# Loads of the experts' weights issued one stage later, 7 scatters moved from the second stage to the third, and another order of fetches in the last stage

## The chip, the cores and the metric

The kernel runs on the 8 cores of one Trainium2 chip. Every core works on one of the 8 sequences of 1024 tokens and has all the weights; the cores exchange nothing. The metric is the device time of the slowest core in microseconds (us). Engines: PE multiplies matrices, DVE and ACT work element by element, POOL (GpSimd) issues the indirect DMAs, SP issues plain DMAs.

## The reference

For a core x is 1024 x 128, and all of it is float32:

```python
xn = layernorm(x)
# s: a state space layer (Mamba 2), run forward and backward over the sequence
s = (mamba2(xn, forward) + reversed(mamba2(reversed(xn), backward))) * 0.5
#   in it: in-projection, causal convolution of 4 taps, silu, scan with exp(dt * A), gate silu(z),
#   y * rsqrt(mean(y * y) + 1e-5) * norm_w, out-projection
# g: a mixture of 160 experts, 8 for each token, and a shared one
probs = sigmoid(xn @ router_w.T + expert_bias)
top_w, top_idx = top_k(probs, 8);  top_w = top_w / (sum(top_w) + 1e-9) * 2.5
routed = sum over the 8 chosen e of  top_w[e] * (silu(xn @ w_gate[e].T) @ w_down[e].T)
shared = silu(xn @ w_gate_shared.T) @ w_down_shared.T
out = x + s * silu(routed + shared)
```

w_gate and w_down have 160 x 64 x 128 numbers each: 5.24 MB, which lie in SBUF as 128 x 10240.

## The kernel before, in words

The program is a row of six stages, each a `nc.Block()` with a program for every engine. At the end of a stage all engines meet: none starts the next stage before the last has finished its part.

1. `route` (L128): layer norm, router, the 8 best experts of each token, and for each pair (token, choice) a slot in a buffer in DRAM, `token_slots`. SP fills the buffer with zeros in 18 DMAs of 512 KB (L193); POOL waits until the slots are known (`slots_done`) and the first 15 of the 18 have landed (`zeroed`), and then begins to scatter.
2. `prepare` (L454): tables for the state space layer (DVE), the sums of |w_gate| over four chunks on ACT (L617), each of which waits for its chunk (`staged_loaded`), from these one power of two as a scale (DVE, PE, L598 to L601), and the first four of eight pieces in which w_gate is split into two float16 parts (`split_high` L444 on ACT, `split_low` L450 on DVE).
3. `run_ssm` with the first of four steps of the state space layer, and the other four pieces of the split.
4. `run_experts`: SP loads groups of 512 slots, PE, ACT and DVE compute them, POOL stores them. It starts when all 64 scatters have landed, and needs w_down (`wd`).
5. `run_ssm` with the other three steps; POOL fetches the experts' results of tiles 0 to 5 (a tile is 128 tokens) and adds those of 0 to 3.
6. `write_out` (L1338): POOL fetches tiles 6 and 7, 8 rows each (k = 0 to 7), and computes `rms` (L1374); DVE adds the rows of tiles 4 to 7 in order (L1402) and finishes each tile (L1407, L1409). POOL's fetch k of tile 7 waits until DVE has added row k of tile 6 (`summed`, L1368).

There are 64 scatters (L95), one for each of 8 tiles and 8 choices, all from POOL. After each comes a `pause` (L85): a memset of 256 columns that POOL waits for. `m.scatter_cuts` (L1488) divides them over the stages: (2, 24) puts 2 in stage 1, 22 in stage 2 and 40 in stage 3.

The weights are loaded by SP, each in four DMAs of 1.31 MB: w_gate into `gate_stage` at the end of stage 1 (L203), w_down into `wd` at the end of stage 2 (L509). Nothing that a planner decides is in the program: the order of each engine's instructions is that of the code.

Of the kernel before, what the change touches and what calls it, by code (L numbers as in the profile page):

```python
# [33 lines left out]
NE, INTER, TOP = 160, 64, 8  # L34
# [28 lines left out]
NCH = 4  # L63
CH = NE * INTER // NCH
# [63 lines left out]
def route(nc, m):  # L128

    with ExitStack() as ctx:  # L130
# [29 lines left out]
        n, k = TILES * NE, TILES * DM  # L160
# [23 lines left out]
        @block.sync  # L184
        def _(sp):
            for h in range(NBLK):
                sp.dma_start(half(x_sb, h), half(m.dram.x_tiles, h)).then_inc(x_loaded[h], 16)

            def zero_slots(n, sem):
                part = m.dram.slots[ZGROUPS * GS * n:ZGROUPS * GS * (n + 1), :].rearrange("(p r) d -> p (r d)", p=P)  # L190
                zeros = m.zero[:].bitcast(F16)
                width = 2 * ZERO
                sp.dma_start(part.rearrange("p (n d) -> p n d", d=width),  # L193
                             zeros.unsqueeze(1).broadcast_to([P, ZGROUPS * GROUP * 2 * DM // width, width])
                             ).then_inc(sem, 16)

            sp.wait_ge(S["zero_ready"], 1)
            for n in range(ZFIRST):
                zero_slots(n, m.zeroed)
            for n in range(ZFIRST, ZCHUNKS):  # L200
                zero_slots(n, m.more_zeroed)
            for c in range(NCH):
                sp.dma_start(m.gate_stage[:, c * CH:(c + 1) * CH], m.dram.w_experts[0][:, c * CH:(c + 1) * CH]  # L203
                             ).then_inc(m.staged_loaded[c], 16)

        @block.gpsimd
        def _(pool):
            G = nc.gpsimd
# [225 lines left out]
def chunk(t, c):  # L434
    return t[:, c * CH:(c + 1) * CH]


def piece(t, c):
    return t[:, c * CH // 2:(c + 1) * CH // 2]


def split_high(nc, m, i, act):

    nc.scalar.activation(piece(m.wg_hi, i), piece(m.gate_stage, i), ACT.Copy, scale=m.up[:, 0:1]).then_inc(m.high_done, 1)  # L444
# [9 lines left out]
def prepare(nc, m):  # L454

    with ExitStack() as ctx:  # L456
# [41 lines left out]
        @block.sync  # L498
        def _(sp):

            sp.wait_ge(S["parts_done"], 1)
            for d in range(2):
                sp.dma_start(m.dram.decay_scratch[d].rearrange("k b t -> b k t"), part[HB * d:HB * (d + 1)]
                             ).then_inc(S["parts_stored"], 16)
            sp.wait_ge(S["parts_stored"], 32)
            sp.dma_start(m.decay_parts[:], m.dram.decay_scratch.rearrange("d k (h b) t -> (d k h) (b t)", h=NH)
                         ).then_inc(m.parts_loaded, 16)
            for c in range(NCH):
                sp.dma_start(chunk(m.wd, c), chunk(m.dram.w_experts[1], c)).then_inc(m.down_loaded, 16)  # L509

        @block.gpsimd
        def _(pool):
# [825 lines left out]
def write_out(nc, m):  # L1338

    with ExitStack() as ctx:  # L1340
        def sem(name):
            return ctx.enter_context(nc.semaphore("wo_" + name))

        def sb(name, shape, dt=F32):
            return ctx.enter_context(nc.sbuf_tensor("wo_" + name, shape, dt))

        x_sb, both, gate, res = (sb(n, [P, TILES, DM]) for n in ("x_res", "both", "gate", "res"))
        mean_eps, rms = sb("mean_eps", [P, 2 * TILES]), sb("rms", [P, 2 * TILES])
        names = "x_loaded eps_done rms_done summed gate_done forward_done both_done gated_done res_done stored"
        S = {n: sem(n) for n in names.split()}  # L1350
        block = ctx.enter_context(nc.Block())
        LATE = range(TILES_BESIDE, TILES)

        @block.sync
        def _(sp):
            sp.dma_start(x_sb[:], m.dram.x_tiles).then_inc(S["x_loaded"], 16)
            for j in range(TILES):
                sp.wait_ge(S["res_done"], j + 1)
                sp.dma_start(m.dram.out_tiles[:, j, :], res[:, j, :]).then_inc(S["stored"], 16)
            sp.wait_ge(S["stored"], 16 * TILES)  # L1360

        @block.gpsimd
        def _(pool):
            G = nc.gpsimd
            for j in LATE:
                for k in range(TOP):
                    if j > LATE[0]:
                        pool.wait_ge(S["summed"], TOP * (j - 1 - TILES_ADDED) + k + 1)  # L1368
                    fetch(nc, m, TOP * j + k, m.landed[k])
                    if j == LATE[0] and k == 0:  # L1370
                        G.tensor_tensor(mean_eps[:], m.mean_sq[:].rearrange("p d n -> p (d n)"),  # L1371
                                        m.eps[:].broadcast_to([P, 2 * TILES]), ALU.add).then_inc(S["eps_done"], 1)
                        pool.wait_ge(S["eps_done"], 1)
                        G.tensor_tensor(rms[:], mean_eps[:], m.minus_half[:], ALU.pow).then_inc(S["rms_done"], 1)  # L1374
                    elif j == LATE[0]:
                        pause(nc, m, pool)

        @block.scalar
        def _(act):
            act.wait_ge(m.added, TOP * TILES_ADDED)  # L1380
            for j in range(TILES_ADDED):
                nc.scalar.activation(gate[:, j, :], m.moe[:, j, :], ACT.Silu).then_inc(S["gate_done"], 1)
            act.wait_ge(S["rms_done"], 1)
            for j in range(TILES):
                nc.scalar.activation(both[:, j, :], m.out[:, 0, j, :], ACT.Copy, scale=rms[:, j:j + 1]  # L1385
                                     ).then_inc(S["forward_done"], 1)
            for j in range(TILES_ADDED, TILES):
                act.wait_ge(S["summed"], TOP * (j - TILES_ADDED + 1))
                nc.scalar.activation(gate[:, j, :], m.moe[:, j, :], ACT.Silu).then_inc(S["gate_done"], 1)  # L1389

        @block.vector
        def _(dve):
            V = nc.vector

            def add_row(j, k):
                n, done = TOP * j + k, TOP * (j - TILES_ADDED) + k
                if j < TILES_BESIDE:
                    dve.wait_ge(m.gathered[j], 16 * TOP)
                else:
                    dve.wait_ge(m.landed[k], 16 * (j - TILES_BESIDE + 1))  # L1400
                need(dve, S["summed"], done)
                V.scalar_tensor_tensor(m.moe[:, j, :], m.fetched[:, n, :], m.pick_w[:, n:n + 1], m.moe[:, j, :],  # L1402
                                       ALU.mult, ALU.add).then_inc(S["summed"], 1)

            def finish(j):
                dve.wait_ge(S["gate_done"], j + 1)
                V.tensor_tensor(both[:, j, :], both[:, j, :], gate[:, j, :], ALU.mult).then_inc(S["gated_done"], 1)  # L1407
                dve.wait_ge(S["gated_done"], j + 1)
                V.tensor_tensor(res[:, j, :], both[:, j, :], x_sb[:, j, :], ALU.add).then_inc(S["res_done"], 1)  # L1409

            dve.wait_ge(S["rms_done"], 1)
            for j in range(TILES):
                dve.wait_ge(S["forward_done"], j + 1)  # L1413
                V.scalar_tensor_tensor(both[:, j, :], m.out[:, 1, j, :], rms[:, TILES + j:TILES + j + 1], both[:, j, :],  # L1414
                                       ALU.mult, ALU.add).then_inc(S["both_done"], 1)
            dve.wait_ge(S["both_done"], TILES)
            dve.wait_ge(S["x_loaded"], 16)
            for j in range(TILES_ADDED):
                finish(j)
            for j in range(TILES_ADDED, TILES):  # L1420
                for k in range(TOP):
                    add_row(j, k)
                finish(j)


def build(nc, ins, outs):
    m, d = Memory(), Memory()
# [16 lines left out]
    with ExitStack() as ctx:  # L1444
# [40 lines left out]
        m.gathered = [sem(f"gathered{j}") for j in range(TILES_BESIDE)]  # L1485

        m.landed = [sem(f"landed{n}") for n in range(TOP)]
        m.scatter_cuts = (2, 24)  # L1488

        with ExitStack() as early:  # L1490

# [18 lines left out]
        def split(j, part, eng):  # L1510

            if j < 0:
                part(nc, m, PIECES + j, eng)
# [3 lines left out]
        with ExitStack() as first:  # L1517
            for step in range(FIRST_STEPS):
                m.conv_out[step] = [first.enter_context(nc.sbuf_tensor(f"conv_out{step}{d}", [P, CONVS // 2, SS], F32))
                                    for d in range(2)]  # L1520
            run_ssm(nc, m, 0, FIRST_STEPS, True, lambda pool: scatter(nc, m, pool, m.scatter_cuts[1], SCATTERS),
                    lambda sp: None, lambda j, dve: split(j, split_low, dve), lambda j, act: split(j, split_high, act))
        with ExitStack() as late:
            for step in range(FIRST_STEPS, NSS):
                m.conv_out[step] = [late.enter_context(nc.sbuf_tensor(f"conv_out{step}{d}", [P, CONVS // 2, SS], F32))
# [61 lines left out]
```

## Time and profile before

| | us |
|---|---|
| median of 3 runs (376.71 to 378.69) | 378.62 |
| the profiled execution, its own time | 380.69 |
| span of its slowest core, core 3 | 379.0 |
| spans of the other seven cores | 368.9 to 374.7 |
| POOL busy | 205.5 (54%) |
| DVE busy | 241.9 (64%) |
| PE busy | 197.4 (52%) |
| ACT busy | 149.4 (39%) |

The profile shows one execution, on its slowest core. The execution's own time is 1.7 us over the span, which runs from the first to the last instruction. No engine is busy for more than two thirds of the span. As all engines meet at each stage's end, a busy share over the whole span says little: a stage lasts as long as its last engine.

### The profile page before, as it was taken

To read this page: it belongs to the slowest core of one execution; us is meant where nothing else is said; L and a number is where in the kernel's file an instruction comes from. 1 tells how busy PE (TensorE), PEld (TensorE's weight loads), DVE (VectorE), ACT (ScalarE), POOL (GpSimd) and SP (SyncE) were. 2 spreads that over 40 slices of the span, in tenths; PEclk is the share of its full clock that TensorE was granted. 3 is DMA by queue.
4 is the path that set the end of the run, shared out by engine and by line. 5 is a ranking of instruction groups with operands and counts; after the bars stand their busy time and mean duration, and the time that the engine had idled before them with its cause. 6 is when DMAs were issued, how large, how long until landed. Compare 5 with 4: busy or idle time off the path is not lost. (4 is left out here: it accounts for less than half of the span.)

```text
span 379.0 us, 5411 instructions; the slowest of 8 cores (368.9 to 379.0 us)
## 1 busy us (share of the span) xinstructions
PE 197.4 (52%) x1481; PEld 162.8 (43%) x1481; DVE 241.9 (64%) x757; ACT 149.4 (39%) x366; POOL 205.5 (54%) x300
## 2 busy tenths in 40 slices
PE   0753031402459750038879687947877998840000
PEld 0641000401238630037768586936765886730000
DVE  3598248710897520019999999734988999730862
ACT  1510048701753410005355354623647787722100
POOL 3500338884888888701222222325885788885843
PEclk9986556555557955558999999995997999995555
DMA  7999993693001111144465554631110111112211
GB/s 198 308 336 287 276 306 118 198 324 143 28 35 42 43 42 42 42 136 147 142 204 160 181 177 157 205 121 25 46 42 21 45 35 43 42 42 63 75 44 42
DMA packets 34358, 46.98 MB, mean 124 GB/s; under 512 B 5172, under 2 KB 24500, under 8 KB 33300
## 3 DMA queue, kind: packets, MB, share of 16 engines
q1 hardware_dynamic: 25924, 29.73, 26.6%
q0 software_dynamic: 6256, 15.48, 12.9%
q10 hardware_dynamic: 2144, 1.37, 1.5%
q8 instruction: 15, 0.25, 0.3%
q14 instruction: 19, 0.16, 0.2%
HBM read 25.24 MB, written 21.32 MB: 123 GB/s over the span
## 5 line engine op out<-in xcount | busy, mean ns | idle before, releaser
L95 POOL DMA_INDIRECT token_slots<-x_parts,slot x64 | 68.3, 1067 | 56.1 <-issue 29.0
L102 POOL DMA_INDIRECT gate_stage<-token_slots,slot x64 | 61.7, 963 | 28.6 <-SPq L745 6.8
L1195 POOL DMA_DIRECT2D token_slots<-gate_stage x27 | 20.4, 755 | 71.2 <-ACT gate_stage L1278 71.2
L1295 DVE COPY gate_stage<-ex_xt_ps 128x1024 f16<-128x1024 f16 x29 | 19.8, 682 | 33.8 <-PE ex_xt_ps L1216 33.5
L1271 ACT ACTIVATE gate_stage<-ex_up_ps,gate_back 128x512 f32<-128x512 f32 x28 | 19.3, 690 | 49.6 <-PE ex_up_ps L1240 49.6
L1247 PE MATMUL ex_y_ps<-wd,gate_stage 128*128 x216 | 30.8, 286 | 11.8 <-DVE gate_stage L1311 11.5
L697 PE MATMUL s_u_ps<-xt,w_in 128*128 128x259 f32 x48 | 19.4, 543 | 27.9 <-PEq L456 19.0
L1216 PE MATMUL ex_xt_ps<-ident,gate_stage 128*128 128x128 f16 x232 | 18.6, 225 | 28.0 <-DMA gate_stage<-token_slots 28.0
L1311 DVE SCALAR_TENSOR_TENSOR gate_stage<-place,bound,gate_stage 128x128 f32<-128x128 f32 x108 | 30.6, 343 | 3.7 <-ACT gate_stage L1271 3.7
L1247 PEld LDWEIGHTS ex_y_ps<-wd,gate_stage 128*128 128x128 f32 x216 | 26.2, 191 | 14.9 <-issue 14.5
L1216 PEld LDWEIGHTS ex_xt_ps<-ident,gate_stage 128*128 128x128 f16 x232 | 16.0, 101 | 29.6 <-issue 28.2
L88 POOL MEMSET rest<- 128x256 f32 x87 | 28.3, 326 | 0.1
L1026 DVE TENSOR_TENSOR_SCAN s_reach<-s_decay_ps,ident 128x512 f32<-128x512 f32 x16 | 19.4, 1213 | 9.5 <-PE s_decay_ps L839 8.9
L697 PEld LDWEIGHTS s_u_ps<-xt,w_in 128*128 128x128 f32 x48 | 11.0, 256 | 33.0 <-issue 21.8
L1278 ACT ACTIVATE gate_stage<-ex_y_ps 128x512 f32<-128x512 f32 x27 | 16.2, 600 | 20.9 <-PE ex_y_ps L1247 20.9
L1238 PE MATMUL ex_up_ps<-gate_stage,wg 128*128 128x128 f16 x112 | 22.3, 225 | 0.2 <-issue 0.2
L1240 PE MATMUL ex_up_ps<-gate_stage,wg 128*128 128x128 f16 x112 | 22.3, 225 | 0.0
L1239 PE MATMUL ex_up_ps<-gate_stage,wg 128*128 128x128 f16 x112 | 22.0, 222 | 0.0
L722 DVE SCALAR_TENSOR_TENSOR s_conv_sums<-s_u_ps,conv_w,s_conv_sums 128x256 f32<-128x256 f32 x24 | 10.1, 477 | 18.3 <-ACT s_conv_sums L709 18.0
L1300 DVE SCALAR_TENSOR_TENSOR gate_stage<-code,picked 128x160 f32<-128x160 f32 x64 | 21.0, 375 | 0.0
L722 DVE SCALAR_TENSOR_TENSOR picked<-s_u_ps,conv_w,picked 128x256 f32<-128x256 f32 x48 | 19.5, 472 | 0.0
L117 POOL TENSOR_TENSOR moe<-moe,gate_stage 128x128 f32<-128x128 f32 x32 | 14.8, 464 | 6.2 <-ACT gate_stage L124 5.6
(237 smaller groups left out, 557.7 us busy)
## 6 DMA issues: line engine op xcount, KB each, us to landing
token_slots<-zero SPq DMA_DIRECT2D x18, 512.0 KB, 13.1
gate_stage<-token_slots SPq DMA_DIRECT2D x31, 256.0 KB, 3.2
token_slots<-gate_stage POOLq DMA_DIRECT2D x27, 256.0 KB, 3.4
gate_stage<-in_w_gate_dram SPq DMA_DIRECT2D x4, 1280.0 KB, 22.3
wd<-in_w_down_dram SPq DMA_DIRECT2D x4, 1280.0 KB, 16.4
token_slots<-x_parts,slot POOLq DMA_INDIRECT x64
gate_stage<-token_slots,slot POOLq DMA_INDIRECT x64
wg<-in_x_dram SPq DMA_DIRECT2D x2, 256.0 KB, 4.9
```

What stands on the lines that cost most here:

```text
L88: nc.gpsimd.memset(m.rest[:], 0.0).then_inc(m.rested, 1)
L95: nc.gpsimd.indirect_dma_start(out=m.dram.slots, out_offset=bass.IndirectOffsetOnAxis(ap=m.slot[:, k:k + 1], axis=0), in_=m.x_parts[:, k / ...
L102: nc.gpsimd.indirect_dma_start(out=m.fetched[:, k, :], out_offset=None, in_=m.dram.slot_out, in_offset=bass.IndirectOffsetOnAxis(ap=m.slot ...
L697: nc.tensor.matmul(self.u_ps[T % 2][:], m.w_in[:, d, cols], m.xt[:, at:at + SS + NCONV - 1], start=True, stop=True).then_inc(self.S["u_rea ...
L722: nc.vector.scalar_tensor_tensor(acc, self.u_ps[T % 2][:, at:at + SS], m.conv_w[:, d, g, tap:tap + 1], acc, ALU.mult, ALU.add).then_inc(se ...
L1216: last = nc.tensor.transpose(xt_ps[g % 2][:, s, P * c:P * (c + 1)], x_in[g % NX][:, c, DM * s:DM * (s + 1)], m.ident16[:])
L1238: nc.tensor.matmul(out, weights(m.wg_hi, at), xh, start=True, stop=False)
L1239: nc.tensor.matmul(out, weights(m.wg_hi, at), xl, start=False, stop=False)
L1240: last = nc.tensor.matmul(out, weights(m.wg_lo, at), xh, start=False, stop=True)
L1247: last = nc.tensor.matmul(y_ps[g % 2][:, P * c:P * (c + 1)], hidden[g % NHIDDEN][:, c, :], weights(m.wd, at), start=True, stop=True)
L1300: nc.vector.scalar_tensor_tensor(hit[:, k % HITS, :], m.code[:, k // TOP, :], m.code8[:, k:k + 1], m.picked[:, k // TOP, :], ALU.is_equal, ...
L1311: last = nc.vector.scalar_tensor_tensor(hidden[g % NHIDDEN][:, c, :], m.place[:], m.bound[:, n:n + 1], raw[g % NHIDDEN][:, c, :], ALU.is_l ...
```

## The change

Four things. The loads of w_gate go from the end of SP's part in stage 1 to the beginning of its part in stage 2. The loads of w_down go from the end of SP's part in stage 2 to stage 3, where SP had nothing. The cuts become (2, 17): 2, 15 and 47 scatters. And in stage 6 POOL computes `rms` behind the fifth fetch of tile 6 instead of behind the first, with no pauses in tile 6, but one after each fetch of tile 7.

```diff
@@ route, SP @@
             for n in range(ZFIRST, ZCHUNKS):
                 zero_slots(n, m.more_zeroed)
-            for c in range(NCH):
-                sp.dma_start(m.gate_stage[:, c * CH:(c + 1) * CH], m.dram.w_experts[0][:, c * CH:(c + 1) * CH]
-                             ).then_inc(m.staged_loaded[c], 16)
...
+def load_down(m, sp):
+
+    for c in range(NCH):
+        sp.dma_start(chunk(m.wd, c), chunk(m.dram.w_experts[1], c)).then_inc(m.down_loaded, 16)
...
@@ prepare, SP @@
+            for c in range(NCH):
+                sp.dma_start(chunk(m.gate_stage, c), chunk(m.dram.w_experts[0], c)).then_inc(m.staged_loaded[c], 16)
+
             sp.wait_ge(S["parts_done"], 1)
...
-            for c in range(NCH):
-                sp.dma_start(chunk(m.wd, c), chunk(m.dram.w_experts[1], c)).then_inc(m.down_loaded, 16)
...
@@ write_out, POOL @@
                     fetch(nc, m, TOP * j + k, m.landed[k])
-                    if j == LATE[0] and k == 0:
+                    if j == LATE[0] and k == TOP // 2:
...
-                    elif j == LATE[0]:
+                    elif j > LATE[0]:
                         pause(nc, m, pool)
...
-        m.scatter_cuts = (2, 24)
+        m.scatter_cuts = (2, 17)
...
             run_ssm(nc, m, 0, FIRST_STEPS, True, lambda pool: scatter(nc, m, pool, m.scatter_cuts[1], SCATTERS),
-                    lambda sp: None, lambda j, dve: split(j, split_low, dve), lambda j, act: split(j, split_high, act))
+                    lambda sp: load_down(m, sp), lambda j, dve: split(j, split_low, dve), lambda j, act: split(j, split_high, act))
```

SP's queue in stages 1 to 3 before; each branch is the border of a stage:

```order
L193 DMA token_slots<-zero 256x1x1024 x18
L203 DMA gate_stage<-in_w_gate_dram 128x2560 x4
L130 UNCONDITIONAL_BRANCH
L498 UNCONDITIONAL_BRANCH
L503 DMA decay_scratch<-pr_part 32x3x128 x2
L506 DMA decay_parts<-decay_scratch 24x1024
L509 DMA wd<-in_w_down_dram 128x2560 x4
L456 UNCONDITIONAL_BRANCH
L1084 UNCONDITIONAL_BRANCH
```

And the same place now:

```order
L193 DMA token_slots<-zero 256x1x1024 x18
L130 UNCONDITIONAL_BRANCH
L500 UNCONDITIONAL_BRANCH
L504 DMA gate_stage<-in_w_gate_dram 128x2560 x4
L508 DMA decay_scratch<-pr_part 32x3x128 x2
L511 DMA decay_parts<-decay_scratch 24x1024
L458 UNCONDITIONAL_BRANCH
L1087 UNCONDITIONAL_BRANCH
L441 DMA wd<-in_w_down_dram 128x2560 x4
```

Each group of four loads has moved over one border, and w_gate's stands ahead of the two small stores of the decay tables.

POOL's queue in stage 6 before, from its branch on (of six more pairs of fetch and pause behind the second fetch, two are shown):

```order
L1362 UNCONDITIONAL_BRANCH
L102 DMA gate_stage<-token_slots,slot 128x128
L1371 TENSOR_TENSOR wo_mean_eps<-mean_sq,eps 128x16
L1374 TENSOR_TENSOR wo_rms<-wo_mean_eps,minus_half 128x16
L102 DMA gate_stage<-token_slots,slot 128x128
L88 MEMSET rest 128x256
L102 DMA gate_stage<-token_slots,slot 128x128
L88 MEMSET rest 128x256
```

And now:

```order
L1365 UNCONDITIONAL_BRANCH
L102 DMA gate_stage<-token_slots,slot 128x128 x5
L1374 TENSOR_TENSOR wo_mean_eps<-mean_sq,eps 128x16
L1377 TENSOR_TENSOR wo_rms<-wo_mean_eps,minus_half 128x16
L102 DMA gate_stage<-token_slots,slot 128x128 x4
L88 MEMSET rest 128x256
L102 DMA gate_stage<-token_slots,slot 128x128
L88 MEMSET rest 128x256
```

`rms` has four fetches more ahead of it. The four fetches behind it are the last three of tile 6 and the first of tile 7, whose pause is the first; before, the eight fetches of tile 7 stood together without any.

## Rows read from the trace of the kernel before

**Rows 1.** The page's first line.
```profile
span 379.0 us, 5411 instructions; the slowest of 8 cores (368.9 to 379.0 us)
```
**Rows 2.** L95's windows of stages 2, 3: length, POOL busy (count), PEclk, DMA share, GB/s
```profile
52.70:88.40 35.70, 22.53 (x22) 0.55 0.71 237
92.90:160.40 67.50, 43.55 (x40) 0.60 0.11 38
```
**Rows 3.** Timeline at the stages' borders: start, us, engine line operation [idle before <-releaser]
```profile
52.13 1.28 ACT L607 ACT_TABLE_LOAD   x1 [30.19 <-PEq L130]
87.99 0.33 POOL L88 MEMSET rest<- 128x256 f32 x1
92.31 0.20 ACT L976 ACTIVATE s_warm<-minus_half 128x1 f32<-128x1 f32 x1 [15.96 <-PEq L456]
139.43 0.28 ACT L972 ACTIVATE out<-s_o_ps 128x128 f32<-128x128 f32 x1 [1.31 <-PE s_o_ps L897]
...
159.07 0.96 POOL L95 DMA_INDIRECT token_slots<-x_parts,slot  x1 [0.28 <-POOL rest L88]
160.03 0.33 POOL L88 MEMSET rest<- 128x256 f32 x1
164.15 11.31 SPq L1174 DMA_DIRECT2D gate_stage<-token_slots  x8
```
**Rows 4.** Windows between stages 1 and 2, 3 and 4; DMA share, GB/s last
```profile
45.10:52.10 7.00, 0.00 (x0) 0.00 (x0) 0.00 (x0) 0.00 (x0) 0.00 (x0) 0.50 1.00 291
160.40:164.10 3.70, 0.00 (x0) 0.00 (x0) 0.00 (x0) 0.00 (x0) 0.00 (x0) 0.50 0.05 18
```
**Rows 5.** Slots known; zero fill 15, issued near 21.6, with its landing; first scatter
```profile
33.65 0.20 DVE L400 CAST slot<-code 128x64 int32<-128x64 f32 x1
token_slots<-zero SPq DMA_DIRECT2D x1, 512.0 KB, 18.5
41.92 1.22 POOL L95 DMA_INDIRECT token_slots<-x_parts,slot  x1 [26.83 <-issue]
```
**Rows 6.** w_down's loads issued at 67.25 and 68.56; core 7's; the fastest 2 us
```profile
wd<-in_w_down_dram SPq DMA_DIRECT2D x1, 1280.0 KB, 8.9
wd<-in_w_down_dram SPq DMA_DIRECT2D x1, 1280.0 KB, 22.1
DMA to landing us min/median/max: 5.9/12.7/19.3
84.00:86.00 2.00, 0.00 (x0) 0.00 (x0) 0.00 (x0) 0.00 (x0) 1.72 (x3) 0.50 0.99 395
```
**Rows 7.** Timeline of stage 2: fourth sum, bound, first four pieces
```profile
63.06 2.34 ACT L617 ACTIVATE out<-gate_stage 128x2560 bf16<-128x2560 f32 x1
67.84 0.14 DVE L598 TENSOR_REDUCE pr_row_bound<-pr_part_sum 128x1 f32<-128x5 f32 x1
70.27 5.12 ACT L444 ACTIVATE wg<-gate_stage,up 128x1280 f16<-128x1280 f32 x4 [2.39 <-DVE up L601]
71.66 5.98 DVE L450 SCALAR_TENSOR_TENSOR wg<-gate_stage,up,wg 128x1280 f16<-128x1280 f32 x4 [1.43 <-ACT wg L444]
```
**Rows 8.** Timeline of the last stage, POOL and DVE
```profile
345.18 0.95 POOL L102 DMA_INDIRECT gate_stage<-token_slots,slot  x1 [4.87 <-PEq L1340]
349.59 1.01 POOL L102 DMA_INDIRECT gate_stage<-token_slots,slot  x1 [0.19 <-issue]
349.94 2.33 DVE L1414 SCALAR_TENSOR_TENSOR wo_both<-out,wo_rms,wo_both 128x128 f32<-128x128 f32 x8 [14.14 <-ACT wo_both L1385]
...
359.15 0.96 POOL L102 DMA_INDIRECT gate_stage<-token_slots,slot  x1 [0.27 <-POOL rest L88]
363.34 3.59 DVE L1402 SCALAR_TENSOR_TENSOR moe<-gate_stage,pick_w,moe 128x128 f32<-128x128 f32 x8
364.44 0.99 POOL L102 DMA_INDIRECT gate_stage<-token_slots,slot  x1 [4.00 <-DVE moe L1402]
373.05 0.95 POOL L102 DMA_INDIRECT gate_stage<-token_slots,slot  x1 [0.27 <-issue]
```

## The prediction

> **What bounds the kernel now.** I read the page's first line, then the windows of the scatters, then the timeline at the stages' borders. The page gives a span of 379.0 us [rows 1]; the execution took 380.7, the median of the runs is 378.6. The program is stages with all engines meeting between them, so I asked of each who ends it. Stage 2 begins at 52.13 (the first row of [rows 3]); its other engines are through at 71.66 + 5.98 = 77.6 [rows 7], but POOL's last pause ends at 87.99 + 0.33 = 88.3. Stage 3 begins at 92.3; ACT is the last of the others at 139.7, while POOL ends at 160.4, and stage 4 begins at 164.15 [rows 3]. So stages 2 and 3 are as long as POOL's scatters: 22 and 40 of them [rows 2]. The reader is to see in [rows 3] what one costs: 0.96 for the DMA, 0.33 for the pause, 0.28 idle, 1.57 us in all. Forty would be 62.8; the stage took 67.5 by [rows 2], since some last longer (mean of the DMA 43.55 / 40 = 1.09).
>
> Between two stages nothing runs. From the end of the last engine to the next stage's start it is 4.0 us behind stage 2, 3.8 behind stage 3, but over 7.0 behind stage 1, and there the DMA engines are full (share 1.00, 291 GB/s) where behind stage 3 they are empty (0.05) [rows 4]. In the last stage DVE waits for `rms` until 349.94 and is then busy almost without a break; POOL's first fetch of tile 7 comes at 364.44, 1.1 us behind the start of DVE's tile 6, and from it the fetches run at 1.23 us each ((373.05 - 364.44) / 7) to the end [rows 8]. That is the path that sets the end.
>
> **The change part by part.**
>
> *a. Stage 1 loses w_gate's loads.* They stood behind the zero fills in SP's queue. The first scatter waits for the 15th fill, issued near 21.6 and landed 18.5 later, near 40.1, not for the slots, which are there at 33.85; it starts at 41.92 [rows 5]. Part of the loads' data already moves while the last fills do. If they cost the fills nothing, the gain is 0; if everything, the scatter starts as long behind the slots as now behind the fill (1.8), at 35.7, 6.2 earlier. I take -1.0, since the fills are ahead in the same queue.
>
> *b. The border behind stage 1* is 7.0 us with full DMA engines. Now no loads are under way there, so I take the 3.8 of [rows 4]'s idle border (160.36 to 164.15): -3.2, with 0 as the other end. What an engine fetches there, its next code above all, would be what waits. The Trainium skill's page "DMA: Bandwidth & Descriptors", section "Queues, rings and completion order", says against this that each DMA engine takes turns between the queues that have work, packet by packet; then a small fetch would wait little, the 7.0 would have another cause, and the sum below would be 3.2 higher. The trace shows one full border only and can't decide.
>
> *c. Stage 2.* POOL has 15 scatters: it starts them some 0.6 after the stage does (the window of [rows 2] begins there), and 15 x 1.57 = 23.6, so it is done 24.2 us into the stage instead of 36.2 (88.3 - 52.1). But now ACT's sums wait for data that is only asked for when the stage begins. I call L the time from the first load's issue to the fourth's landing. The same size was loaded as w_down: the first chunk landed after 8.9 us, the fourth 22.1 after its own issue, which was 1.3 later than the first's (68.56 and 67.25): L = 23.4 [rows 6]. Behind it stand the fourth sum, 2.4 with its read-out [rows 7], then from the reduction of the sums to the first piece 70.27 - 67.84 = 2.4, then to the last piece's end 77.64 - 70.27 = 7.4. With 0.1 for the issue the stage's work ends at L + 12.3 = 35.7 instead of 36.2: -0.5. So the cover has turned round: the loads were hidden beside scatters, now the scatters end 11 us before the chain. DVE's tables are on the way too (they need the sums 1 and 2 first, since ACT has the decay behind them), yet they are done before the fourth sum. Bounds on L: core 7's fourth chunk took 19.3, so 20.6; all data at the rate of the best 2 us, 395 GB/s, 5.24 MB in 13.3 us [rows 6]. I stay with core 3's 23.4, as the slowest core counts, and keep -10.6 (L = 13.3) and +2 (L = 26) as ends. The Trainium skill, same page, section "Specifications", puts what memory gives one core at about 358 GB/s; by it, as an estimate, the data alone would need 14.6 us and the sum would be up to 9 us lower. The row with 395 is over that figure, and the whole transfer of w_down was far under it.
>
> *d. Stage 3* has 47 scatters instead of 40 and POOL ends it by 20.7 us (160.4 against 139.7 [rows 3]), so each of the seven counts: 7 x 1.57 = +11.0. At the stage's mean of 67.5 / 40 = 1.69 it would be +11.8. w_down's loads now run beside its first 24 us. In stage 2 they ran beside scatters and PE, and the 22 scatters there took 35.7 us, 1.62 each [rows 2]; so I take 0 for it. They must land before stage 4, 70 us later, and do. Bounds: 9.0 (if of a scatter only the DMA and the pause count, 1.29) and 14 (if 15 scatters beside the loads take 0.2 more each).
>
> *e. `rms` later.* Four fetches more stand ahead of it, without pauses, as in tile 7: 4 x 1.23 = +4.9 [rows 8]. DVE can't start before, and from 349.94 to its tile 6 at 363.34 it waits for nobody but ACT's short steps, so all moves by 4.9, to 368.3. Tile 6's last fetch is earlier than before and no longer near. Bounds: 0, if something else held DVE, and 6.4 at 1.59 a fetch, the step of paused ones ((359.15 - 349.59) / 6).
>
> *f. Pauses in tile 7.* Its eight fetches follow one another on the path: 7 steps of 1.59 instead of 1.23, +2.5, bounds 0 and 3.2.
>
> Sum: -1.0 - 3.2 - 0.5 + 11.0 + 4.9 + 2.5 = +13.7. Against the profiled execution that is 394.4, against the median 378.6 it is 392.3, and the median is what I predict.
>
> **The rivals.**
>
> *B. The loads are quick.* With the cores' queues empty at stage 2's start, L comes near the best rate, 13.3 to 17, not 23.4. c becomes about -8.5 and the total +5.7: 384.3. For it: the best 2 us; against it: no core loaded w_down in under 20 us, with the same neighbours loading beside it.
>
> *C. The last stage hides its edits* (e and f cost nothing, because the tail is set by landings): +6.3, 384.9. Against it: the fetches of tile 7 wait for DVE by name, and DVE's idle 14.14 us ends with the step behind `rms` [rows 8].
>
> *D. The loads disturb what is beside them.* w_down's loads slow stage 3's scatters, or the 8 cores' loads of w_gate in step make L 26: +4 more, or b stays 0: about 396.5.
>
> *E. Not slower: the early traffic was the brake.* Its one place is the DMA engines in stages 1 and 2. Freed of w_gate, the fills land before the slots are known (a = -6.2), the border is short (-3.2), and the loads, alone, land by L = 11.9, from where on POOL's 24.2 us end stage 2 (c = -12.0), which pays for d. Total -6.2 - 3.2 - 12.0 + 11.0 + 7.4 = -3.0: 375.6. It decides from L under 12, or 440 GB/s, which no row shows; the +7.4 of the last stage stand even then.
>
> **How the numbers follow.** Forecast 69%, B 12%, C 7%, D 9%, E 3%. Within 0.5% (1.9 us) is about what a measurement can't tell from no change; it would take the low ends of a to c together, 2%, half from B and half from E. E's rest gives faster 2%, and slower has 96%. The forecast's own range is 387 to 396 (L from 20 to 25, a from -3 to 0, b from -3.2 to 0). To leave out no more than 2 in 10 on both sides I go down to B and C: 384.0 to 397.0.
>
> **What would show it.** Step a: the first scatter near 41; b: some 4 us without work behind stage 1. c: in stage 2 the fourth sum waits for a load, the last `split_low` and not POOL ends the stage, near 36 us into it; POOL idle there for over 10 us. d: stage 3 about 11 us longer, POOL last by over 30. e: DVE's first work of the last stage 9.7 us behind POOL's first fetch instead of 349.94 - 345.18 = 4.8. f: tile 7's fetches at 1.6. The forecast is wrong if L is under 17, if tile 6 on DVE starts no later in its stage than now, or if stage 3 grows by less than 9.

## The result, and the profile after

| | before | after |
|---|---|---|
| median of 4 runs each, on one chip | 378.65 us (376.71 to 381.94) | 386.62 us (384.0 to 388.52) |
| the profiled execution | 380.69 us | 386.04 us |

The ratio is 1.0207, 95% interval 1.0146 to 1.0267: the change made the kernel slower, by 8.0 us; whether by more than 2% the interval leaves open. I had forecast 392.3, which is 5.7 too high. Ratios here, and the times and ratios of the experiments, are taken over undisturbed executions, those in which neither half of the chip (cores 0 to 3, 4 to 7) ran slow, and a ratio is not always the quotient of the two medians.

The slowest core of the profiled execution is now core 7. Three parts of its page, of the span, the slices and the loads:

```profile
span 384.3 us, 5508 instructions; the slowest of 8 cores (375.7 to 384.3 us)
POOL 4400688058888888402213222318858888848064
DMA  7999298049311111065555556621111111122111
gate_stage<-in_w_gate_dram SPq DMA_DIRECT2D x4, 1280.0 KB, 11.5
```

A slice is 9.6 us. POOL's hole behind stage 2 is the 0 in the eighth slice (67 to 77 us), and the scatters of stage 3 fill eight slices behind it; the DMA engines are full while w_gate comes and again while w_down does, and nearly idle for most of stage 3.

The timeline of the same core, of stages 1 to 3 (start, duration, engine, line, operation, idle before and its releaser):

```profile
43.82 3.24 SPq L504 DMA_DIRECT2D gate_stage<-in_w_gate_dram  x4
67.22 2.34 ACT L620 ACTIVATE out<-gate_stage 128x2560 bf16<-128x2560 f32 x1 [1.30 <-DMA gate_stage<-in_w_gate_dram]
67.38 0.33 POOL L88 MEMSET rest<- 128x256 f32 x1
73.51 5.94 DVE L452 SCALAR_TENSOR_TENSOR wg<-gate_stage,up,wg 128x1280 f16<-128x1280 f32 x4 [1.43 <-ACT wg L446]
79.76 0.20 ACT L979 ACTIVATE s_warm<-minus_half 128x1 f32<-128x1 f32 x1 [1.56 <-PEq L458]
80.39 0.96 POOL L95 DMA_INDIRECT token_slots<-x_parts,slot  x1 [12.68 <-POOLq L458]
158.34 0.33 POOL L88 MEMSET rest<- 128x256 f32 x1
163.03 5.42 SPq L1177 DMA_DIRECT2D gate_stage<-token_slots  x6
```

The fourth sum (67.22) waits for its load, which was issued at 43.8: L = 23.4 from first issue to landing, as forecast. POOL is done at 67.7; it then stands idle for 12.7 us. DVE ends the stage at 73.51 + 5.94 = 79.45. **And then stage 3 begins at once**, 0.3 us later, where I had put 4. In [rows 3] POOL's pause was the last work of stage 2 and 4.0 us followed. Behind stage 3, where POOL is last again, the border is there: 158.67 to 163.03, 4.4 us.

The windows of the two idle stretches, then of the scatters' line (length, busy time and count, granted clock, DMA share, GB/s):

```profile
42.50:43.80 1.30, 0.00 (x0) 0.00 (x0) 0.00 (x0) 0.00 (x0) 0.00 (x0) 0.50 0.14 50
159.30:162.90 3.60, 0.00 (x0) 0.00 (x0) 0.00 (x0) 0.00 (x0) 0.00 (x0) 0.50 0.00 0
44.40:68.00 23.60, 14.46 (x15) 0.57 0.83 266
79.70:160.00 80.30, 50.17 (x47) 0.63 0.30 104
```

They answer to [rows 4] and [rows 2]: behind stage 1 the full share of 1.00 is now 0.14 and the border 1.4 us instead of over 7; 15 scatters fill 23.6 us of stage 2, 47 fill all of stage 3.

The last stage of core 7, which answers to [rows 8]:

```profile
343.84 0.95 POOL L102 DMA_INDIRECT gate_stage<-token_slots,slot  x1 [4.87 <-PEq L1343]
349.97 2.94 POOL L1377 TENSOR_TENSOR wo_rms<-wo_mean_eps,minus_half 128x16 f32<-128x16 f32 x1
353.44 2.33 DVE L1417 SCALAR_TENSOR_TENSOR wo_both<-out,wo_rms,wo_both 128x128 f32<-128x128 f32 x8 [18.98 <-ACT wo_both L1388]
366.81 3.53 DVE L1405 SCALAR_TENSOR_TENSOR moe<-gate_stage,pick_w,moe 128x128 f32<-128x128 f32 x8
367.43 1.02 POOL L102 DMA_INDIRECT gate_stage<-token_slots,slot  x1 [10.76 <-DVE moe L1405]
378.40 0.96 POOL L102 DMA_INDIRECT gate_stage<-token_slots,slot  x1 [0.27 <-POOL rest L88]
```

DVE waits 19.0 us for `rms` where it waited 14.1, and starts 9.6 behind POOL's first fetch instead of 4.8. The fetches of tile 7 go by (378.40 - 367.43) / 7 = 1.57.

**One table for all.** As every stage begins on all engines together, each trace can be cut at the first instruction of a stage. This table has medians over the 8 cores of one execution, in us: the first scatter, from it to stage 2, the stages 2 to 5 each with the border behind it, from stage 6's start to DVE's first work in it, from there to DVE's last, and the sum, as the median of DVE's last ends.

| kernel | first scatter | to stage 2 | 2 | 3 | 4 | 5 | to DVE | rest | end |
|---|---|---|---|---|---|---|---|---|---|
| before | 40.7 | 10.2 | 38.4 | 71.6 | 94.6 | 81.7 | 5.4 | 27.2 | 370.2 |
| after | 38.6 | 4.7 | 35.0 | 83.2 | 94.9 | 81.7 | 10.3 | 28.9 | 378.0 |
| loads late | 37.6 | 5.1 | 39.5 | 71.8 | 95.1 | 81.7 | 5.4 | 27.2 | 364.4 |
| last stage only | 39.5 | 10.0 | 38.9 | 71.8 | 94.6 | 81.7 | 10.3 | 28.8 | 376.1 |
| cuts only | 39.5 | 10.0 | 33.5 | 83.2 | 94.6 | 81.8 | 5.4 | 27.2 | 375.8 |
| w_gate late | 38.3 | 4.8 | 43.1 | 71.7 | 94.5 | 81.7 | 5.4 | 27.2 | 367.1 |
| pauses at the border | 39.0 | 4.5 | 40.7 | 71.6 | 95.8 | 81.6 | 5.4 | 27.2 | 366.4 |
| cuts (2, 21) | 39.0 | 4.7 | 35.2 | 76.5 | 94.1 | 81.8 | 5.4 | 27.2 | 364.9 |
| memset of 32 | 38.8 | 4.6 | 34.9 | 63.2 | 94.7 | 81.7 | 5.4 | 27.2 | 352.4 |
| rms first | 39.1 | 4.8 | 39.0 | 71.7 | 94.9 | 81.8 | 3.8 | 26.8 | 363.0 |
| rms first, memset of 160 | 38.2 | 4.5 | 36.2 | 64.7 | 95.1 | 81.7 | 3.8 | 26.8 | 352.2 |

The slowest core lies above these medians for a reason that is not the change's: in every execution one or two cores need 85 to 91 us in stage 5 (before, core 3: 86.4; after, core 7: 85.1), in all kernels. What it is stays open. So the stages' medians tell the parts apart and the runs tell the total. By the table the change costs +7.8, by the runs +8.0. Medians of parts need not add up exactly to the median of the end.

### The profile page after: what moved, and what is told of

Read it like the earlier page. It is cut to its first block and busy times, and to the rows that moved or that the text cites. A ratio compares the mean times of both kernels' runs of the same rounds, so it can differ in the third digit from the quotient of the medians.

```text
span 384.3 us, 5508 instructions; the slowest of 8 cores (375.7 to 384.3 us)
## 1 busy us (share of the span) xinstructions
PE 194.6 (51%) x1509; PEld 161.6 (42%) x1509; DVE 243.7 (63%) x762; ACT 150.3 (39%) x368; POOL 205.1 (53%) x302
## 5 line engine op out<-in xcount | busy, mean ns | idle before, releaser
L95 POOL DMA_INDIRECT token_slots<-x_parts,slot x64 | 66.8, 1044 | 56.4 <-issue 26.2
L102 POOL DMA_INDIRECT gate_stage<-token_slots,slot x64 | 61.5, 960 | 34.8 <-DVE moe L1405 12.4
L1250 PE MATMUL ex_y_ps<-wd,gate_stage 128*128 x224 | 32.0, 286 | 11.8 <-DVE gate_stage L1314 11.4
L1314 DVE SCALAR_TENSOR_TENSOR gate_stage<-place,bound,gate_stage 128x128 f32<-128x128 f32 x112 | 31.8, 346 | 4.1 <-ACT gate_stage L1274 4.1
L1250 PEld LDWEIGHTS ex_y_ps<-wd,gate_stage 128*128 128x128 f32 x224 | 27.1, 191 | 15.0 <-issue 14.6
L1243 PE MATMUL ex_up_ps<-gate_stage,wg 128*128 128x128 f16 x116 | 23.2, 225 | 0.0
L1241 PE MATMUL ex_up_ps<-gate_stage,wg 128*128 128x128 f16 x116 | 23.1, 225 | 0.1
L1242 PE MATMUL ex_up_ps<-gate_stage,wg 128*128 128x128 f16 x116 | 22.9, 222 | 0.0
L1405 DVE SCALAR_TENSOR_TENSOR moe<-gate_stage,pick_w,moe 128x128 f32<-128x128 f32 x32 | 11.2, 350 | 9.5 <-DMA gate_stage<-token_slots,slot 7.2
```

The lines of the kernel that those rows point to most:

```text
L95: nc.gpsimd.indirect_dma_start(out=m.dram.slots, out_offset=bass.IndirectOffsetOnAxis(ap=m.slot[:, k:k + 1], axis=0), in_=m.x_parts[:, k / ...
L102: nc.gpsimd.indirect_dma_start(out=m.fetched[:, k, :], out_offset=None, in_=m.dram.slot_out, in_offset=bass.IndirectOffsetOnAxis(ap=m.slot ...
L1241: nc.tensor.matmul(out, weights(m.wg_hi, at), xh, start=True, stop=False)
L1242: nc.tensor.matmul(out, weights(m.wg_hi, at), xl, start=False, stop=False)
L1243: last = nc.tensor.matmul(out, weights(m.wg_lo, at), xh, start=False, stop=True)
L1250: last = nc.tensor.matmul(y_ps[g % 2][:, P * c:P * (c + 1)], hidden[g % NHIDDEN][:, c, :], weights(m.wd, at), start=True, stop=True)
```

## The experiments

**The theory and its rival.** Three edits are in the change. Theory A after the result: the late loads are a gain, and the cuts and the last stage each lose about as much. Rival B: the late loads are no gain by themselves, and the cuts save in stage 2 about what they cost in stage 3. Three kernels take one edit each.

**Late loads alone.** The changed kernel with the old cuts and the old last stage:

```diff
-        m.scatter_cuts = (2, 17)
+        m.scatter_cuts = (2, 24)
-                    if j == LATE[0] and k == TOP // 2:
+                    if j == LATE[0] and k == 0:
...
-                    elif j > LATE[0]:
+                    elif j == LATE[0]:
```

> Both groups of loads moved as in the change, with the cuts (2, 24) and the last stage of before. Theory A (the loads' move is a gain, the cuts and the last stage are what costs): the first scatter 2 us earlier, the border behind stage 1 near 1.4 us instead of 7.0, stage 2 ended by POOL again and as long as before (38 to 39.5 us with its border), stage 3 71.6 to 72.5: 7 us faster than before, 371 to 372. Theory B (the loads beside stages 2 and 3 disturb them, and the gain in stage 1 is given back): stage 2 longer than 40 us or stage 3 longer than 74, in all not faster than 376.

Measured: 370.4 us beside 377.8 of before, ratio 0.9794 (0.9719 to 0.9868). It is **7.4 us faster**: one third of the change was worth having. By the table the first scatter is 3.1 earlier, the border behind stage 1 is 5.1 shorter, and stage 2 is 1.1 longer. Behind its stage 2, on core 4, POOL's last pause and stage 3's first instruction:

```profile
80.84 0.33 POOL L88 MEMSET rest<- 128x256 f32 x1
83.47 0.20 ACT L979 ACTIVATE s_warm<-minus_half 128x1 f32<-128x1 f32 x1 [6.33 <-PEq L458]
```

From 81.17 to 83.47 are 2.3 us. The same two rows of the kernel before, on core 0 and not on core 3 that [rows 3] show:

```profile
84.41 0.33 POOL L88 MEMSET rest<- 128x256 f32 x1
87.05 0.20 ACT L976 ACTIVATE s_warm<-minus_half 128x1 f32<-128x1 f32 x1 [14.17 <-PEq L456]
```

Also 2.3. Seven of the eight cores of before have 2.25 to 2.35 there; core 3's 4.0, from which I had argued, is the exception. Its w_down was still landing, until 90.7, 2.4 us behind POOL's last pause; on no other core did it land more than half a microsecond behind it.

**The last stage alone.** The kernel before with only this:

```diff
-                    if j == LATE[0] and k == 0:
+                    if j == LATE[0] and k == TOP // 2:
...
-                    elif j == LATE[0]:
+                    elif j > LATE[0]:
                         pause(nc, m, pool)
```

> Only the edit of the last stage. By the two traces, DVE's first work there comes 4.9 us later and the rest takes 1.7 us more: 6.6 us slower than before, 385.2. If the two traces differ there for another reason (what stages 2 and 3 leave behind), less than 3 us slower.

Measured: 384.1 beside 377.8, ratio 1.0141 (1.0062 to 1.0219). To DVE's first work +4.9, the rest +1.6: both terms stand alone as they stand in the sum. On core 1:

```profile
351.73 2.32 DVE L1414 SCALAR_TENSOR_TENSOR wo_both<-out,wo_rms,wo_both 128x128 f32<-128x128 f32 x8 [17.38 <-ACT wo_both L1385]
```

**The cuts alone.** The kernel before, its loads where they were:

```diff
-        m.scatter_cuts = (2, 24)
+        m.scatter_cuts = (2, 17)
```

> Only the cuts, (2, 17), with the loads where they were before. Stage 2's other engines are through 25.5 us after its start and POOL's 15 scatters after some 24.8, while w_down is being loaded. Theory A (the border behind a stage that POOL ends costs 4 us with idle DMA engines and 7 with full ones): the stage with its border lasts 31 to 32.5 us. Theory B (full DMA engines have no part in it; 4 us wherever POOL is last or nearly so): 28.5 to 29.5. Stage 3 11 us longer in both; so 3 to 4.5 us slower than before by A, 1 to 1.5 by B.

Measured: one execution, 383.09. Stage 3 is +11.6, as in the change. Stage 2 is 33.5, only 4.9 shorter, though seven scatters (11.0 us) left it. The rest went into the border: 33.5 is longer than either theory had it, and nearer to A's 31 to 32.5 than to B's 28.5 to 29.5. Core 1's timeline:

```profile
75.72 0.33 POOL L88 MEMSET rest<- 128x256 f32 x1
83.86 0.20 ACT L976 ACTIVATE s_warm<-minus_half 128x1 f32<-128x1 f32 x1 [10.23 <-PEq L456]
```

And its window between the two:

```profile
76.00:83.80 7.80, 0.00 (x0) 0.00 (x0) 0.00 (x0) 0.00 (x0) 0.04 (x1) 0.50 0.97 341
```

POOL's last pause ends at 76.05, stage 3 begins at 83.86, and in between the DMA engines are busy with w_down for 97% of the time. With POOL done 7 scatters earlier the border moves into the loads and grows from 2.3 to 7.8. So far Theory A holds in each part: loads -5.8, cuts +6.9 (after without its last stage against "loads late": stage 2 -4.5, stage 3 +11.4), last stage +6.6, together +7.7.

**Which load is it?** A border behind POOL's work that is long when the DMA engines are full would explain the gain of the late loads; an earlier first scatter alone would not. This kernel moves only w_gate's loads and leaves w_down's at the end of stage 2, so that the second border is full and the first idle:

```diff
@@ prepare, SP, behind decay_parts @@
+            load_down(m, sp)
...
-                    lambda sp: load_down(m, sp), lambda j, dve: split(j, split_low, dve), lambda j, act: split(j, split_high, act))
+                    lambda sp: None, lambda j, dve: split(j, split_low, dve), lambda j, act: split(j, split_high, act))
```

> Only w_gate's loads moved; w_down's stay behind the decay tables at the end of stage 2, so they are under way when POOL ends it (w_gate's loads end some 24 us into the stage, w_down's last 20 more). The cuts are (2, 24). The border behind stage 1 is 1.4 us as in the change. Theory A (full DMA engines make the border long): the border behind stage 2 is near 7 us instead of 4, and the kernel gains 4.5 us against before. Theory B (they don't): it is 4 us, and the gain is 7.

Measured: one execution, 379.36, no faster than before's 377.8, but its two slowest cores were long in stage 5 (87.0 and 91.4); by the table it ends at 367.1, 3.1 ahead of before and 2.7 behind "loads late". All of these 2.7 and a little more are in stage 2, 43.1 against 39.5: its border is 4.5 to 7.0 us, on core 1 from 79.24 to 86.3, with full DMA engines. The window there:

```profile
79.30:86.30 7.00, 0.01 (x1) 0.04 (x1) 0.00 (x0) 0.03 (x1) 0.00 (x0) 0.50 0.99 372
```

**Who waits at a border?** It may be time that POOL's issued DMAs need to finish (then rest on POOL before the border would use it up), or a price that comes after POOL's last instruction, whatever that is. "Loads late" with four pauses more:

```diff
@@ prepare, POOL, behind the last scatter @@
+            for _ in range(4):
+                pause(nc, m, pool)
```

> e1 with four more pauses on POOL behind the last scatter of stage 2 (2.4 us of memsets, no DMA). Theory A (the border behind POOL is a price that POOL pays after its last instruction, whatever it was): stage 3 begins 2.4 us later, stage 2 with its border 41.9 us instead of 39.5, 4 us between POOL's last memset and the next stage. Theory C (the border is the last scatter's own unfinished work, which memsets can lie beside): stage 2 stays at 39.5, and the gap behind the last memset is 1.6.

Measured: one execution, 373.33. The last scatter of stage 2 on core 1, the five pauses behind it, and stage 3:

```profile
78.33 2.25 POOL L95 DMA_INDIRECT token_slots<-x_parts,slot  x1 [0.28 <-POOL rest L88]
80.59 1.80 POOL L88 MEMSET rest<- 128x256 f32 x5
84.69 0.20 ACT L981 ACTIVATE s_warm<-minus_half 128x1 f32<-128x1 f32 x1 [6.24 <-PEq L458]
```

82.39 to 84.69: again 2.3 us, and stage 2 is 1.2 longer (the four took less than I had put). With idle DMA engines the price is paid behind POOL's last instruction and isn't used up by waiting before it.

The trace has a name for it. At each stage's end POOL's queue has a DRAIN, an instruction that the timelines above leave out, and the next stage begins some 0.3 us behind its end where POOL is last. Here is the one behind stage 1 of the kernel before (core 3; ns, start), then all packets that moved in that border, 45.1 to 52.1 (count, MB, share; q1 has SP's DMAs, q0 POOL's), then the DRAIN behind stage 2 of the kernel with four pauses more (core 1):

```profile
L130 POOLq DRAIN  x1: 6644/6644/6644, 45.2 to 45.2; - x1
q1 hardware_dynamic: 205, 1.90, 95.2%
q0 software_dynamic: 64, 0.13, 4.8%
L458 POOLq DRAIN  x1: 1847/1847/1847, 82.6 to 82.6; - x1
```

The DRAIN has two parts. With idle DMA engines its length goes by the scatters of its stage, the same on all cores: about 0.9 us for 2 of them, 1.6 for 19, 1.85 for 22, 3.3 for 40, 3.55 for 43, 3.9 for 47. Four pauses more leave the 1.85 as it is, though the last scatter's packets are then through 1.1 us before it begins. With full DMA engines it also lasts until the scatters have landed. The 64 packets of q0 are those of stage 1's two scatters, which had started at 41.92 and 43.76; they moved from 47.15 to 51.41, among those of w_gate's loads, and the DRAIN ended at 51.89. In all 40 full borders of "before", "last stage only", "cuts only" and "w_gate late" it ends 0.4 to 1.6 us behind the last of these packets. So what makes a border long is that the scatters' own packets come late among those of the loads.

**Does another engine hide it?** "Loads late" with cuts (2, 21), so that 19 scatters end stage 2 about when the split does.

```diff
-        m.scatter_cuts = (2, 24)
+        m.scatter_cuts = (2, 21)
```

> e1 with the cuts (2, 21): 19 scatters in stage 2, POOL done 30.4 us after its start, 5 us ahead of the last piece of the split. Theory A or C (the 4 us behind POOL can lie beside other engines' work): stage 2 lasts 35 us with its border, 4.5 less than e1, and stage 3 has three scatters more, 4.7 us: the same time as e1 within 1 us. If the border were paid at every stage's end, whoever is last: stage 2 39 us, and 4.7 us slower than e1.

Measured: one execution, 374.08; by the table 364.9 against 364.4. Stage 2 is 4.3 shorter and stage 3 4.7 longer. A border that DVE's split covers is not paid, as POOL's DRAIN then runs beside the split; but each scatter moved costs its 1.57 in stage 3, where POOL is last anyway, so nothing is won. It also says what was wrong with (2, 17): it moved four scatters past the point from which stage 2 no longer gets shorter, 4 x 1.57 = 6.3 us, and the table has +6.9 for it.

The borders behind POOL that all these show, in us:

| behind | DMA engines idle | DMA engines full | another engine last |
|---|---|---|---|
| stage 1 | 1.4 to 1.5 (after, loads late, four more) | 6.1 to 7.7 (before), 5.5 to 7.4 (cuts only) | |
| stage 2 | 2.25 to 2.35 (before, loads late) | 4.5 to 7.0 (w_gate late), 7.8 to 8.8 (cuts only); 4.0 where w_down's end reached into it (before, core 3) | 0.3 (after) |
| stage 3 | 3.8, 4.05, 4.35 (with 40, 43, 47 scatters) | | |

**A shorter pause.** POOL's step sets stages 2 and 3, and of its 1.57 us the memset is 0.33. "Loads late" with a memset of 32 columns instead of 256 behind each scatter:

```diff
-    nc.gpsimd.memset(m.rest[:], 0.0).then_inc(m.rested, 1)
+    nc.gpsimd.memset(m.rest[:, 0:columns], 0.0).then_inc(m.rested, 1)
...
-        pause(nc, m, pool)
+        pause(nc, m, pool, 32)
```

> e1 with the memset behind each scatter 32 columns wide instead of 256. If a scatter's step is DMA, memset and idle one after the other, the step falls from 1.57 by 0.2 to 0.25 us; over 62 scatters of stages 2 and 3 that is 12 to 15 us off (stage 3 60 to 63 us, stage 2 bound by the split at 35): 357 to 360. If POOL's rests hide the descriptors' writing, the DMA instruction grows by what the memset loses, and the time stays at 370.

Measured: 367.6 and 370.6 beside 381.0. The time is near the second expectation, but not for its reason: a scatter stayed at 0.96 us, the step did fall, and on four cores stage 3 took 61.7 to 61.8 instead of 71.8. The first expectation holds on those four and misses the slowest core. On the other four it took 64.6, 69.0, 71.2 and 74.1, **longer than their scatters**. The pauses on core 1 as a group (busy, mean ns):

```profile
L88 POOL MEMSET rest<- 128x32 f32 x64 | 8.9, 138 | 0.1
```

And the end of its stage 3 as a timeline:

```profile
133.17 0.96 POOL L95 DMA_INDIRECT token_slots<-x_parts,slot  x1 [0.28 <-issue]
134.57 0.42 DVE L1048 TENSOR_TENSOR s_later<-s_y_ps,prefix_tok 128x256 f32<-128x256 f32 x1 [22.51 <-remote]
137.55 0.38 ACT L970 ACTIVATE s_later<-s_o_ps 128x256 f32<-128x256 f32 x1 [20.22 <-remote]
137.99 1.22 PE L900 MATMUL s_o_ps<-w_out,s_later 128*128 128x128 f32 x4 [20.62 <-ACT s_later L970]
```

DVE stood for 22.5 us and ACT for 20.2, and both came back only when POOL's last scatter (133.17) had been issued; PE waited for ACT. "Remote" says only that no record ends where the semaphore rises. By the code both wait for PE: L1048 for the semaphore of the matmuls at L877, L970 for that of the transposes at L892. The records of these end at 107.98 and 108.69, and their semaphores rise at 134.54 and 137.53. As the ends of PE's records are modelled, the trace doesn't tell whether PE's work or only its signals came 27 and 29 us late, and why they did stays open. That close scatters bring it about, the three lengths of pause show: with 32 columns waits of this kind of over 1.5 us stand on cores 0 to 3, up to 22.5 us each; with 160 (below) on cores 1 to 3, up to 9.1; with 256, in all ten traces that have it, on six cores of eighty, up to 2.8. The pause is no idle time.

**The last stage the other way.** If four fetches ahead of `rms` cost 4.9, the one that is left should cost 1.2. "Loads late" with `rms` ahead of the first fetch and no pauses in tiles 6 and 7:

```diff
+            G.tensor_tensor(mean_eps[:], m.mean_sq[:].rearrange("p d n -> p (d n)"),
+                            m.eps[:].broadcast_to([P, 2 * TILES]), ALU.add).then_inc(S["eps_done"], 1)
+            pool.wait_ge(S["eps_done"], 1)
+            G.tensor_tensor(rms[:], mean_eps[:], m.minus_half[:], ALU.pow).then_inc(S["rms_done"], 1)
...
-                    if j == LATE[0] and k == TOP // 2:
...
-                    elif j > LATE[0]:
-                        pause(nc, m, pool)
```

> e1 with the opposite of the change's edit in the last stage: mean_eps and rms ahead of the first fetch, no pause in either tile. DVE's first work there comes 1.2 us earlier than in e1 (4.2 instead of 5.4 behind the stage's start), and all behind it too, since tile 6's rows still land in time: 369.4 against 370.6. If tile 6's rows become the late ones, the rest of the stage grows by as much, and nothing is gained.

Measured: 369.6 beside 381.0, ratio 0.9683 (0.9620 to 0.9746). DVE begins 3.8 into the stage instead of 5.4, -1.6 and so a little more than the 1.2, and the rest is 0.4 shorter: `rms` is on the path at either end of the scale. Core 1:

```profile
336.86 2.94 POOL L1371 TENSOR_TENSOR wo_rms<-wo_mean_eps,minus_half 128x16 f32<-128x16 f32 x1
340.33 2.33 DVE L1414 SCALAR_TENSOR_TENSOR wo_both<-out,wo_rms,wo_both 128x128 f32<-128x128 f32 x8 [10.93 <-ACT wo_both L1385]
```

**A pause in the middle.** The kernel just told with a memset of 160 columns behind each scatter, and beside it the same kernel unchanged:

```diff
-        pause(nc, m, pool)
+        pause(nc, m, pool, 160)
```

> e8 with the memset behind each scatter 160 columns wide: between e1's 256 and e7's 32. The memset took 0.33 us at 256 columns and 0.14 at 32, so some 0.25 here, and a scatter's step 1.48: 40 scatters of stage 3 take 3.4 us less and stage 2's 22 take 1.9 less. If the other engines' long waits of e7 in stage 3 come only when POOL leaves them less than some rest, and 0.25 is enough: stage 3 68 us on all cores, in all 5 us faster than e10. If they grow steadily with every bit of rest taken away: some cores over 72 us in stage 3, and no gain on the slowest core.

> e8's kernel again, beside e9 on one chip, to have their times side by side: 368 to 371, stage 3 71.7 us on all cores.

Measured: **361.1, ratio 0.9468 (0.9384 to 0.9552)**, and 370.7, ratio 0.9736 (0.9669 to 0.9803), beside 379.9 of before. The shorter pause is worth 9.6 us by the runs, where I had expected 5. Stage 3 took 64.7 on the median core (expected 68), and 67.6 on core 3, where the waits of the last experiment are back, smaller: POOL's last pause ends at 140.39, DVE comes back at 141.95 and ends what is left of the stage, and stage 4 begins at 147.1:

```profile
140.15 0.24 POOL L88 MEMSET rest<- 128x160 f32 x1
141.95 0.42 DVE L1048 TENSOR_TENSOR s_later<-s_y_ps,prefix_tok 128x256 f32<-128x256 f32 x1 [9.14 <-remote]
142.03 0.38 ACT L970 ACTIVATE s_later<-s_o_ps 128x256 f32<-128x256 f32 x1 [6.28 <-remote]
```

So 160 columns are near the edge, and a length between 160 and 256 was not run. The groups of core 4, which has no such wait (busy and mean ns behind the first bar):

```profile
L95 POOL DMA_INDIRECT token_slots<-x_parts,slot x40 | 39.7, 993 | 13.7 <-POOL rest L88 10.8 <-POOLq L458 2.9
L88 POOL MEMSET rest<- 128x160 f32 x40 | 9.8, 246 | 0.0
```

And core 4 of "loads late", with the long pause:

```profile
L95 POOL DMA_INDIRECT token_slots<-x_parts,slot x40 | 43.8, 1094 | 13.8 <-POOL rest L88 10.8 <-POOLq L458 2.9
```

The pause is 0.08 us shorter, but a scatter is also 0.10 shorter, 993 ns against 1094, as fewer of them last 2.3 us (below): 40 x 0.18 = 7.2, and stage 3 lost 7.1 by the table. The kernel beats both others, the one before by some 19 us.

## Why the prediction was right, and where it was not

The direction and the three places were right, the size was 5.7 us too high. The sum missed in its borders, steps b and c. Term by term, in medians of the 8 cores:

| step | forecast | measured |
|---|---|---|
| a, first scatter | -1.0 | -2.1 |
| b, border behind stage 1 | -3.2 | -5.5 |
| c, stage 2 with its border | -0.5 | -3.4 |
| d, stage 3 with its border | +11.0 | +11.6 |
| e, `rms` later | +4.9 | +4.9 |
| f, pauses in tile 7 | +2.5 | +1.7 |
| stages 4 and 5 | 0 | +0.3 |
| sum | +13.7 | +7.5 |

**c failed, and b with it, in one and the same assumption:** that a border is some 4 us, whoever ends the stage and wherever it stands. The work of stage 2 came out as worked out: on core 7 L = 23.4 and the split's end 35.6 us into the stage (forecast 35.7), on core 3 L = 22.6 and 34.8. But I compared it with POOL's 36.2 and let the border of 4.0 stand on both sides of the difference. With DVE last it is 0.3. On core 3, for which I had made the sum, stage 2 with its border went from 40.1 to 35.1, of which 3.7 are the border. The page of before had the warning: I took 4.0 from one core, and that core's border was the only one of eight into which w_down's landing reached by more than half a microsecond.

**b.** The direction was right, as the border is long with full DMA engines. I took 3.8 for an idle one, from behind stage 3, the nearest idle row; behind stage 1 it is 1.4. The 3.8 came behind 40 scatters and stage 1 has 2, and POOL's DRAIN goes by their number. That the loads and not the place were the cause I had left open beside the rule of the Trainium skill, page "DMA: Bandwidth & Descriptors", section "Queues, rings and completion order", that a DMA engine takes turns between queues packet by packet, and beside what I drew from it, that a small fetch would then wait little. The two kernels that have a full border behind stage 2 decide against b = 0: 7.8 and 7.0 us there, 2.3 without the loads. The reason I gave, an engine's next code, isn't borne out: on core 3 no packet of code is among those of the border, only the loads' 205 and the scatters' 64. These 64 are the small transfer there, and it did wait: the second scatter's last packet was through 7.7 us after the scatter's start (43.76 to 51.41), and in the changed kernel after 1.9 (41.18 to 43.09, core 7). So what I drew from the rule, little waiting, isn't what the trace shows; whether the turns go packet by packet it doesn't decide.

**a** reads -2.1 for -1.0; it lies between its bounds. One execution says little here: the first scatter comes at 39.5 to 40.7 in the three kernels of the table with w_gate's loads in stage 1 and at 37.6 to 39.1 in the eight without, so the spread is as large as the difference, and the medians of the two sets, 39.5 and 38.7, are 0.8 apart.

**d** was right: seven scatters at 1.57 are 11.0, and the border behind stage 3 grew from 3.8 to 4.4. w_down's loads beside it cost nothing that shows.

**e** was right to the tenth, in the change and by itself. **f** was mis-sized: seven steps went from 1.23 to 1.57, +2.4, and not to 1.59, but the first fetch of tile 7 starts 0.6 behind DVE's tile 6 instead of 1.1, and that gives 0.5 back, in "last stage only" as well. Why it does is open.

**The rivals.** B (L of 13.3 to 17) came near the total, +5.7, by another way than what happened: L was 20.7 to 23.5 over the eight cores. By the figure of the Trainium skill, page "DMA: Bandwidth & Descriptors", section "Specifications", about 358 GB/s for one core, the estimate was 14.6 us; the measured 5.24 MB in 23.4 us are 224 GB/s, while all 8 cores load at once. C (the last stage hides its edits) fell with "last stage only". D (the loads disturb what is beside them) didn't come about: L was not 26, the border behind stage 1 shrank, and 47 scatters beside w_down's loads took what they were put at. E asked for three things at once; the first two came about in part, a at -2.1 and b beyond its -3.2, and the third, L under 12, did not.

## What to carry to other kernels

Where engines meet between stages, ask for each border who ends the stage and what the DMA engines do at that moment, and read it on all cores: it is a term of the sum with its own size, from 0.3 to 8.8 us here. Moving work out of a stage pays only up to the point at which another engine ends it; of the seven scatters moved here three paid for themselves (4.3 us off stage 2, 4.7 on stage 3) and four were a plain loss. A change that loses may hold a part that gains: take it apart before dropping it.

## What the runs showed of the hardware that I had not expected

**The border behind GpSimd.** It is 1.4, 2.3 and 3.8 us behind stages 1, 2 and 3 with idle DMA engines, and 0.3 where another engine is last. It is GpSimd's DRAIN at the stage's end. Its idle length grows by some 0.08 us for each indirect DMA of the stage from 19 to 47 of them (1.6 to 3.9 us), and it isn't shortened by GpSimd resting before it; why is open. Loads under way add 2 to 6.5 us, as the DRAIN then ends only behind the last packet of these DMAs.

**Scatters too close together stop the others.** With memsets of 0.14 us between them DVE and ACT waited for semaphores of PE for up to 22.5 us at a time, on half the cores; with 0.25 us for up to 9.1, on three; with 0.33 us for up to 2.8, on six cores of eighty. All the cores concerned at the two short lengths are cores 0 to 3, which are one die; why is open.

**A scatter that begins within a piece of DVE's split mostly takes 2.3 us instead of 0.96.** In the trace of the kernel before, 41 of the 56 that do take over 1.5 us, and no other scatter does. On core 7 of the changed kernel, in stage 3:

```profile
87.43 0.96 POOL L95 DMA_INDIRECT token_slots<-x_parts,slot  x1 [0.28 <-POOL rest L88]
88.89 1.54 DVE L452 SCALAR_TENSOR_TENSOR wg<-gate_stage,up,wg 128x1280 f16<-128x1280 f32 x1
89.00 2.28 POOL L95 DMA_INDIRECT token_slots<-x_parts,slot  x1 [0.28 <-issue]
```

It begins 0.1 us behind the split's piece and ends 0.85 behind it. How many of them there are depends on how the two rhythms fall together, and that is why the mean of a scatter is 1.09 and not 0.96 in the long stages.
